# The last layer's second value block: where TensorE multiplies it in a decoder kernel

### What does this kernel compute?

```python
x = x + L0_attn(layernorm(x))                  # 32 heads of 128, int4 codes with scales
x = x + L0_xattn(layernorm(x), ctx, mask, ...) # 32 heads of 128
x = x + L0_ffn(layernorm(x))                   # gate and low-rank experts
x = x + L1_attn(layernorm(x))                  # "narrow": 32 heads of width 16
x = x + L1_xattn(layernorm(x), ctx)            # the last attention, CROSS1
x = x + L1_ffn(layernorm(x))

# L1_xattn: 32 query heads share 8 key and value heads, G = 4
q = (query @ Wq + bq).reshape(B, L, NKV, G, HDIM)
k_, v_ = jnp.split(kv @ Wkv + bkv, 2, axis=-1)   # kv is ctx: it doesn't depend on x
scores = jnp.einsum('blkgd,bmkd->bkglm', q, k) * scale
attn = jax.nn.softmax(scores, axis=-1)
o = jnp.einsum('bkglm,bmkd->blkgd', attn, v).reshape(B, L, NHEAD * HDIM)
return o @ Wo + bo
```

### What was edited?

The second value block of CROSS1 moves in ORDER from behind the query block of step 1 to ahead of the query block of step 0. Its twelve matmuls are made in three groups of four, in place of the three calls of `stay_busy(4)` at the narrow layer's end and at the head of the norm ahead of CROSS1. The result goes to the bank `proj1`, not `proj0`; VectorE reads it at the end of CROSS1's step 0 (`values_back(1)`, behind the row maximum), and the product of the queries of step 1, which uses `proj1` too, waits for that read (`bank_before`). In step 1 the turns of probabilities and queries stand behind the query product, with no product around them.

```diff
@@ -67,8 +67,6 @@
         blocks.append((layer, LATE_KV[s], 1))
     if ahead:
         blocks.append((layer, "v", s + 1))
-    if layer == CROSS1 and s == 1:
-        blocks.append((layer, "v", 1))
     return blocks
 
 
@@ -78,7 +76,8 @@
     def steps(layer):
         return [block for s in range(STEPS + 2) for block in step_blocks(layer, s)]
     return ([(SELFATT, "k", 0), (SELFATT, "v", 0)] + steps(SELFATT) + [(CROSS0, "k", 1)] + steps(CROSS0)
-            + [("moe", "a", 0), (CROSS1, "k", 1), ("moe", "b", 0), (NARROW, "q", 0), (CROSS1, "v", 0), (NARROW, "o", 0)]
+            + [("moe", "a", 0), (CROSS1, "k", 1), ("moe", "b", 0), (NARROW, "q", 0), (CROSS1, "v", 0), (NARROW, "o", 0),
+               (CROSS1, "v", 1)]
             + steps(CROSS1) + [("ffn", "w", 0)])
 
 
@@ -491,7 +490,7 @@
                 return score0 if (kind, i) == ("v", 0) else y_bank
             if layer == CROSS0:
                 return (proj0, proj1)[[t for t in tasks if t[0] == CROSS0].index(task) % 2]
-            return proj1 if kind in "kv" and task != (CROSS1, "v", 1) else (proj0, proj1)[i % 2 if kind == "q" else 0]
+            return proj1 if kind in "kv" else (proj0, proj1)[i % 2]
         read_count, seen = {}, {"act": 0, "dve": 0}
         for task in tasks:
             seen[reader(task)] += len(query_parts(task[0], task[2])) if task[1] == "q" else 1
@@ -639,10 +638,34 @@
                 for _ in range(products):
                     pe.matmul(proj0, identR[:], causal4[:].rearrange("p h k -> p (h k)"), start=True, stop=True)
 
+            def last_values():
+
+                task = (CROSS1, "v", 1)
+                n = NUMBER[task]
+                wait_read(pe, bank_before(task))
+                for third in range(3):
+                    for kt in range(KT):
+                        if third < 2 and kt == 0:
+                            stream.wait_half_ready(pe, n, third)
+                        if third < 2:
+                            tile = third * 2 + kt // 2
+                            stationary, moving = contextT[:, HI, tile, :], stream.tile(n, tile, (HI, LO)[kt % 2])
+                        else:
+                            stationary, moving = contextT[:, LO, kt, :], stream.tile(n, kt, HI)
+                        done = pe.matmul(bank_of(task), stationary, moving, start=third == 0 and kt == 0,
+                                         stop=third == 2 and kt == KT - 1, skip_group_check=True)
+                    if third == 2:
+                        done.then_inc(used, 1)
+                    yield
+
+            values_left = last_values()
+
             def norm(number):
 
                 waits = number > NORM_OF[CROSS0]
-                if waits:
+                if number == NORM_OF[CROSS1]:
+                    next(values_left)
+                elif waits:
                     stay_busy(4)
                 for kt in range(KT):
                     if kt % 2 == 0:
@@ -830,15 +853,13 @@
                             turn_k((SELFATT, "k", 1))
                             project(task, between=lambda: turn_probs(layer, 0))
                             pe.wait_ge(k_ready, K_TURNS[SELFATT, "k", 1])
-                        elif task == (CROSS1, "v", 1):
-                            project(task, between=lambda: turn_on_the_way(layer, s))
                         elif task == (CROSS0, "v", 1):
                             project(task, between=lambda: turn_q(layer, s))
                         elif task != (CROSS0, "v", s + 1):
                             project(task)
-                    if s == 1 and layer == CROSS0:
+                    if s == 1 and layer != SELFATT:
                         turn_probs(layer, 0)
-                    if s < STEPS and (layer == SELFATT or (layer, s) in ((CROSS0, 1), (CROSS1, 0))):
+                    if s < STEPS and (layer == SELFATT or (layer, s) in ((CROSS0, 1), (CROSS1, 0), (CROSS1, 1))):
                         turn_q(layer, s)
                     if 1 <= s <= STEPS:
                         attend(layer, s - 1)
@@ -913,10 +934,10 @@
                     turn_probs(NARROW, s - NARROW_LAG + 1)
                 if s >= NARROW_LAG:
                     attend(NARROW, s - NARROW_LAG)
-            stay_busy(4)
+            next(values_left)
             pe.wait_ge(narrow_out_ready, 1)
             turn(turn0, hidden, narrow_out_turned)
-            stay_busy(4)
+            next(values_left)
             pe.wait_ge(outT_high, outs(NARROW))
             whole_block((NARROW, "o", 0), y_bank, turned_outT, True, True,
                         between=lambda: pe.wait_ge(outT_ready, lows(NARROW)))
@@ -1032,7 +1053,7 @@
                     if 1 <= s <= STEPS and layer == SELFATT:
                         normalize(layer, s - 1)
                     last = step_blocks(layer, s)[-1]
-                    late = [last] if last in ((SELFATT, "k", 1), (SELFATT, "v", 1), (CROSS0, "v", s + 1), (CROSS1, "v", 1)) else []
+                    late = [last] if last in ((SELFATT, "k", 1), (SELFATT, "v", 1), (CROSS0, "v", s + 1)) else []
                     for task in step_blocks(layer, s):
                         if task[1] != "o" and task not in late:
                             if reader(task) == "act":
@@ -1357,8 +1378,6 @@
                                                  bias.unsqueeze(2).broadcast_to([128, len(heads), S]),
                                                  ALU.mult, ALU.add).then_inc(q_ready, 1)
                     low((layer, "q", s))
-                if (CROSS1, "v", 1) in step_blocks(layer, s):
-                    values_back(1)
                 if s < STEPS and (layer, s) != (CROSS0, 0):
                     row_max(layer, s)
                 if (layer, s) == (CROSS0, 1):
@@ -1371,8 +1390,8 @@
                     dve.wait_ge(small_high, 1)
                     dve.tensor_tensor(small_w[:, LO], small_raw[:], as_f32(small_w[:, HI]), ALU.subtract)\
                        .then_inc(small_ready, 1)
-                if (CROSS1, "v", 1) in step_blocks(layer, s):
-                    low((CROSS1, "v", 1))
+                if (layer, s) == (CROSS1, 0):
+                    values_back(1)
                 if 2 <= s <= STEPS:
                     low((layer, "o", s - 2))
```

### Where does the old version spend its time?

The page is one execution under the profiler, slowest core; times in us unless marked ns, Lnnn a source line. Parts: engine busy times, 40 slices in busy tenths (PEclk is TensorE's granted clock), DMA queues, the critical chain, the costliest instruction groups (busy, mean ns, idle before and its releaser), DMA issues.

```text
span 416.4 us, 6376 instructions; the slowest of 8 cores (408.5 to 416.4 us)
## 1 busy us (share of the span) xinstructions
PE 373.6 (90%) x1681; PEld 267.2 (64%) x1681; DVE 293.5 (70%) x441; ACT 240.4 (58%) x541; POOL 117.1 (28%) x96
## 2 busy tenths in 40 slices
PE   2699979999999886999999997778899989999996
PEld 1245535555556565788878876666668766787764
DVE  1588645677475898989888878675795368888733
ACT  4011434343666569788888877365473367888630
POOL 0012110111331110220221046852810086674501
PEclk9999998999999998999999999898998899999999
DMA  6999779977789999989999964953364038881000
GB/s 164 266 299 259 201 187 287 298 226 233 224 240 229 299 329 327 345 304 224 339 306 362 324 206 153 364 198 101 102 187 167 2 103 245 260 266 39 0 2 25
DMA packets 28754, 90.49 MB, mean 217 GB/s; under 512 B 4352, under 2 KB 5120, under 8 KB 28720
## 3 DMA queue, kind: packets, MB, share of 16 engines
q1 hardware_dynamic: 28720, 90.09, 71.0%
HBM read 89.81 MB, written 0.26 MB: 216 GB/s over the span
## 4 chain that ended last, share of the span: by engine, by line
PE 63%; DVE 12%; DMA 12%; issue 6%; ACT 3%; SPq 2%; DVEq 0%; POOL 0%; ACTq 0%; POOLq 0%
DMA weights_raw<-weights_q 12%; PE proj_bank L159 10%; PE y_bank L159 7%; PE y_bank L175 7%; PE proj_bank L164 5%; PE proj_bank L175 5%; PE score_bank L768 4%; PE y_bank L164 4%; PE turn_bank L626 4%; DVE weights_split L275 3%; PE probsT_bank L626 3%; PE outT_bank L790 3%; PE outT_bank L782 2%; PE outT_bank L787 2%; ACT weights_split L257 1%
## 5 line engine op out<-in xcount | busy, mean ns | idle before, releaser
L267 POOL TENSOR_TENSOR weights_split<-weights_raw,weights_split 128x512 fp32r<-128x512 f32 x67 | 94.7, 1436 | 132.8 <-ACT weights_split L257 66.9
L257 ACT ACTIVATE weights_split<-weights_raw 128x1024 fp32r<-128x1024 f32 x114 | 116.3, 1053 | 24.1 <-PE y_bank L164 10.6
L275 DVE TENSOR_TENSOR weights_split<-weights_raw,weights_split 128x1024 fp32r<-128x1024 f32 (+1 forms) x89 | 116.2, 1345 | 10.0 <-ACT weights_split L257 8.1
L159 PE MATMUL proj_bank<-weights_split,contextT 128*128 128x512 f32 x160 | 42.7, 406 | 1.5 <-DVE weights_split L275 0.9
L175 PE MATMUL y_bank<-weights_raw,v_step 128*128 128x512 f32 x88 | 43.7, 597 | 0.0
L159 PE MATMUL proj_bank<-weights_split,xT 128*128 128x512 f32 x144 | 37.5, 402 | 2.4 <-ACT xT L953 1.2
L159 PE MATMUL y_bank<-weights_split,outT 128*128 128x512 f32 x144 | 38.2, 409 | 0.6 <-ACT outT L992 0.4
L159 PEld LDWEIGHTS proj_bank<-weights_split,contextT 128*128 128x128 f32 x160 | 29.3, 188 | 9.5 <-issue 3.6
L983 ACT ACTIVATE probs<-score_bank,neg_max 128x128 f32<-128x128 f32 x74 | 26.2, 368 | 14.0 <-DVE neg_max L1291 13.9
L159 PEld LDWEIGHTS y_bank<-weights_split,outT 128*128 128x128 f32 x144 | 28.0, 197 | 8.2 <-issue 1.5
L1543 POOL TENSOR_TENSOR q_tok<-direct,crossed 128x512 f32<-128x512 f32 x9 | 11.8, 1307 | 73.2 <-DVE crossed L1249 72.7
(11 more groups left out here) (222 smaller groups left out, 657.1 us busy)
## 6 DMA issues: line engine op xcount, KB each, us to landing
weights_raw<-weights_q SPq DMA_DIRECT2D x50, 512.0 KB, 8.3
weights_raw<-weights_o SPq DMA_DIRECT2D x50, 512.0 KB, 7.1
weights_raw<-weights_k SPq DMA_DIRECT2D x24, 512.0 KB, 9.9
weights_raw<-weights_v SPq DMA_DIRECT2D x24, 512.0 KB, 8.8
head_mask<-in_position_bias SPq DMA_DIRECT2D x8, 256.0 KB, 8.4
head_mask<-in_scales SPq DMA_DIRECT2D x6, 256.0 KB, 7.6
kT_step<-in_scales SPq DMA_DIRECT2D x4, 256.0 KB, 8.2
weights_raw<-weights_moe_a SPq DMA_DIRECT2D x2, 512.0 KB, 7.4
```

Of the source, the lines that this page charges most:

```text
L159: pe.matmul(out, stationary(HI, kt), moving(part, kt), start=first and kt == 0 and part == HI, stop=False, skip_group_check=True)
L257: act.activation(self.split_tiles(n, HI, half * h, half * (h + 1)), self.raw_tiles(n, half * h, half * (h + 1)), ACT.Copy).then_inc(self.h ...
L267: pool.tensor_tensor(self.split_tiles(n, LO, t, t + 1), self.raw_tiles(n, t, t + 1), as_f32(self.split_tiles(n, HI, t, t + 1)), ALU.subtra ...
L275: dve.tensor_tensor(self.split_tiles(n, LO, a, z), self.raw_tiles(n, a, z), as_f32(self.split_tiles(n, HI, a, z)), ALU.subtract).then_inc( ...
```

### What were the times without the change?

| | |
|---|---|
| time, median of two runs | 419.95 us |
| the profiled execution | 417.93 us, span of its slowest core (core 0) 416.4 us |
| spans of all cores | 408.5 to 416.4 us |
| PE busy | 373.6 us, 90% of the span, 1681 matmuls |
| DVE, ACT, POOL busy | 293.5, 240.4, 117.1 us |
| chain that ended last | PE 63%, DVE 12%, DMA 12%, issue 6%, ACT 3% |
| granted TensorE clock, core 0 | 0.974 of full speed |

### Did it help?

Change in run time: +1.6%.

The changed kernel takes 425.79 us (median of 11 runs, 423.9 to 430.1) against 419.95 us before (median of 10 runs). The ratio is taken without the runs in which the cores of a die had a lower granted clock, whatever the kernel, so it isn't the quotient of the two medians: it is 1.0161, 95% interval 1.0109 to 1.0214. So the change costs 1.6%, about 6.8 us (5.8 between the medians). That it is slower is clear; whether by more than 2% the interval leaves open.

What follows compares the result with a forecast made beforehand. TensorE was taken to bound the last attention, busy 14.97 of 15 us from 350 us on. The terms 5.5 + 2.0 - 3.0 - 1.0 made it 3.5 us slower, 423.5 us, 8 times in 10 between 418.5 and 428.

Steps and rivals of the forecast that it cites:

- The wait for the bank: Step 1 of CROSS1: the query product waits for VectorE to read the values, so it starts 5.5 us later.
- The chain of splits: Ahead of step 1's query product: ScalarE to 338.9 us, then VectorE's 1.8, 0.7 and 0.7, giving 342.1 us.
- The twelve products removed from step 1 and the wait that had stood behind them: Step 1 of CROSS1: 3.0 us gained from the products, 1.0 us from the next query product's wait for the values' bank.
- the uncovered copy of the probabilities: Behind step 1's query product: the copy stands behind ScalarE's next splits, which no product covers any more, 2.0 us lost.
- The clock: Idle TensorE may lose its clock; twelve products at half speed would add 3 us more, outside the sum.
- The prediction's second figure with the clock in it, 426.5 us: Whole kernel: the forecast of 423.5 us with 3 us more for twelve products at half speed.
- nothing changes where TensorE is full: Last attention from 350 us on: TensorE is full, so nothing there gives the 3.5 us loss back.
- The strongest way to the other side, 416 us: Second block's split short or hidden, bank read by 338 us, removed 4.0 us count in full; no chance of its own.

### Why was the prediction right, and where it was short?

The prediction said 423.5 us (418.5 to 428), slower by 3.5; measured were 425.79, slower by 1.6% or about 6.8 us by the ratio. Direction and main mechanism were right, but the loss was about twice the sum: two terms, both of the clock, were left out of it or unforeseen. Stretches below are in the last attention, medians of the eight cores.

**The main cause.** Of the 6.6 us that the last attention and what follows it lost, 5.7 are one wait. The query product of step 1 can't start until VectorE has read the moved values out of its bank, and that read stands in VectorE's program behind a row maximum that itself stands behind the splits of two weight blocks. TensorE idles 5.46 us there on core 0. The change in the order of blocks brought the second block: ScalarE splits 3.89 us ahead of the softmax in place of 2.00. The maximum also starts the softmax, so the same two blocks hold up the probabilities. With the values read early and the second block's splits put off, the time was back at 1.0011 of before (0.9964 to 1.0058). The values read early alone left 1.0107, the splits put off alone 1.0176.

**The wait for the bank was predicted as 5.5 us and measured as 5.70**, from the start of the first query product to that of the second: 11.44 us in place of 5.73. The chain of splits (two pairs of 2.0 us), subtraction, maximum and read was added up term by term and came out to within 0.3 us of the trace. It rests on each engine working through its program in order. The Trainium skill says so in "PSUM — Partial Sum Buffer", section "Engine vs sequencer instructions", for the queues of ScalarE, VectorE and GpSimd; by that rule a read can't overtake a split ahead of it, and the trace agrees: on core 0 the product was finished at 328.9 us of its span, and the read of its result began at 341.0.

**The twelve products removed from step 1 and the wait that had stood behind them were predicted as 4.0 us of gain, the uncovered copy of the probabilities as 2.0 of loss.** Together that is 2.0 of gain; from the end of the query product of step 1 to the start of the next it is 7.38 us before and 5.10 after, 2.3 of gain. The wait for the copy was there (1.75 us).

**The clock was the mis-sized term.** The prediction named half clock as something that "may" add 3 us and left it out of its sum. After the wait the query product took 4.70 us in place of 3.01, so 1.7 us. With the idle time filled by 18 unread products it took 3.00 us, but the stretch from the first query product to that of step 2 gained only 0.4 us, because the clock then fell in the next wait (the attention behind it took 2.05 us in place of 1.10), and from the first query product to the end nothing was gained (92.0 us). In the kernel with the splits put off, where the wait was 3.24 us, the clock fell as well, for nearly the whole product (5.42 us). "The default state is throttled, and activity releases the throttle", says the Trainium skill in "TensorE: Matmul & The Clock Gate", section "What's actually happening". The trace agrees in that on core 0 the granted clock fell to 0.50 in the wait, stayed there for more than 2 us of full work behind it (0.50 from 342 to 344 us, 0.68 on average in the next two), and was back at 1.00 from 346 us on. The prediction's second figure with the clock in it, 426.5 us, lies nearer to the time measured than its forecast, in part by luck: of its 3 us for a whole product at half clock 1.7 came there, and another 1.6 at the end of the kernel, where it looked for none.

**The end of the kernel was not in the prediction at all.** It said that nothing changes where TensorE is full, which held from the query product of step 2 to that of step 7 (41.42 us against 41.43). But the feed-forward product behind the attention ran at half clock on six of eight cores, 1.5 us each, and on none before. This isn't the direct work of the change: with 24 unread products put into the kernel before, so that TensorE was full where the changed kernel stands idle, three of eight cores had it. Each kernel has one profiled execution, so it isn't shown either that the kernel before never has it. What decides whether it comes is open.

The sum by the traces: 5.70 + 1.69 - 2.28 + 1.57 = 6.68 us, against 6.61 from the first query product to the end, and about 6.8 by the times.

**The strongest way to the other side, 416 us, needed the bank to be read by 338 us and all 4.0 us of removed work and wait to count. With the bank read early and the second block put off, the 4.0 us still didn't come.** TensorE then has its query product done and waits 2.50 us for the probabilities and 0.81 for their copy (core 4), just where the removed products had stood. Those twelve products had been free cover for the softmax of step 0. With these waits filled by ten unread products, so that the clock stays up, 0.7 us of the 4.0 were left as gain on six of eight cores, in one run.

### What carries over to other kernels?

Work moved from a full stretch into dead time gains only what its old place didn't cover: look at what the other engines compute meanwhile. When a product is moved ahead, move the read of its bank as well, and count in each engine's program what now stands ahead of that read and of the next dependent step; an order of weight blocks shifted by one can pull a whole block of splits in front of a softmax. Two delays in a row hide each other: from the query product of step 0 to that of step 2 the early read alone gained 2.1 us, the splits put off alone nothing, both together 5.4. So try them together before dropping a theory.

### What did the runs show of the hardware?

A cut of 2.2 us in TensorE's idle time (from 5.46 to 3.24 us, with the second block's splits put off) went with a slower product behind it, 5.42 us against 4.70, so the end of that product moved by only 1.5 us; the idle time and the fall of the clock don't shrink together. Keeping TensorE busy in one wait (18 unread products) moved the fall to the next, behind a wait of 1.75 us: attention took 2.05 us in place of 1.10, though on core 0 of the changed kernel it had followed the same 1.75 us at full clock. And the same instructions at the end of the kernel ran in about 27.8 or in about 29.4 us, both on cores of one execution: the longer time on none of eight cores in the kernel before, with the values read early, and with both delays taken away; on six in the changed kernel, five with its wait filled by 18 products, two with the splits alone put off, three in the kernel before with a delay of 24 products, and two with both delays taken away and the waits that were left filled.
